# Attention and expert layer on one core: value products ahead of the projections in the last six steps, the maxima's turn, a load, a rescaling and a router step moved

### What is the reference?

```python
x = x + tanh(g_xattn[0]) * xattn(layernorm(x), ctx_1024, ctx_1024, ...)   # softmax(q k^T / 4) v, then Wo
x = x + tanh(g_ffn[0]) * ffn(layernorm(x), ...)
# ffn: logits = x @ w_router; top 2 of 8 experts, softmax over their two logits
#      expert e: silu(proj) * gate @ fc2_w[e], with proj, gate = split(x @ fc1_w[e])
#      plus silu(x @ gate_w) * (x @ up_w) @ down_w
```

### What was edited?

Five places change the order of work; no work is added or removed. The DMA queue issues pieces 4 and 5 of a group's operands ahead of `load_max` instead of behind it. GpSimd's `scale_context(5)` stands ahead of two `add_part` instead of behind them. VectorE turns the next group's maxima after the second pair of maxima in step 1 instead of after the first. TensorE issues the value products ahead of `tail` in a step, which matters where `tail` does something, in the last six steps. In the shared path the router product of sequence 2 and its row transpose stand one product later each.

```diff
@@ sync
                 if 0 < i and i + 3 < GROUPS:
                     load_group(i + 3, (0, 1))
                     sp.wait_ge(exp_done, G * (TB * i + 1))
-                    load_group(i + 3, (2, 3))
+                    load_group(i + 3, range(2, UNIT))
                 if i + 1 < GROUPS:
                     load_max(i + 1)
-                if 0 < i and i + 3 < GROUPS:
-                    load_group(i + 3, (4, 5))
@@ gpsimd
             rstd_second(0)
+            scale_context(TURNED // 2 - 2)
             add_part(TURNED, 2)
             add_part(TURNED, 3)
-            scale_context(TURNED // 2 - 2)
             rstd_second(1)
@@ vector
-                        if kt == 1 and h == 0 and i + 1 < GROUPS:
+                        if kt == 1 and h == 1 and i + 1 < GROUPS:
                             turn_max(i + 1)
@@ tensor
                     scores(kt, 3)
-                    tail(TB * i + kt - TAIL)
                     if kt:
                         values(i, kt - 1)
                     elif i:
                         values(i - 1, TB - 1)
                     if kt == 1 and i > TURNED:
                         out_transpose(i - 1)
+                    tail(TB * i + kt - TAIL)
@@ tensor
             gate_or_up(0, 2, 0)
+            gate_or_up(0, 2, 1)
             router(2)
-            gate_or_up(0, 2, 1)
+            gate_or_up(0, 3, 0)
             router_rows(2)
-            gate_up(0, 3)
+            gate_or_up(0, 3, 1)
             gate_or_up(1, 0, 0)
```

### What did one profiled run look like?

The page is one execution under the profiler, slowest core; times in us unless marked ns, Lnnn a source line. Parts: engine busy times, 40 slices in busy tenths (PEclk is TensorE's granted clock), DMA queues, the critical chain, the costliest instruction groups (busy, mean ns, idle before and its releaser), DMA issues.

```text
span 454.0 us, 8400 instructions
## 1 busy us (share of the span) xinstructions
PE 432.8 (95%) x2294; PEld 223.9 (49%) x2294; DVE 314.2 (69%) x719; ACT 267.9 (59%) x564; POOL 223.2 (49%) x345
## 2 busy tenths in 40 slices
PE   8999989999999898999988999999999999999997
PEld 8654443333333333333554464766555555555745
DVE  1884968999899898998447767555565665631674
ACT  1545459999999999999545212034666676631110
POOL 5345536777787777767542777711323323222000
PEclk9999999999999999999989999999999999999999
DMA  7779863334444444353815552322223223312921
GB/s 254 245 219 261 246 201 120 85 86 103 108 109 104 97 97 106 88 120 105 264 53 155 164 185 107 123 77 70 84 83 92 80 86 89 90 46 69 378 96 48
DMA packets 45501, 58.93 MB, mean 130 GB/s; under 512 B 12496, under 2 KB 25680, under 8 KB 45456
## 3 DMA queue, kind: packets, MB, share of 16 engines
q1 hardware_dynamic: 38864, 46.05, 35.6%
q0 software_dynamic: 4960, 10.53, 6.9%
q10 hardware_dynamic: 1632, 1.84, 1.3%
HBM read 36.35 MB, written 19.81 MB: 124 GB/s over the span
## 4 chain that ended last, share of the span: by engine, by line
PE 61%; POOL 13%; DVE 9%; issue 9%; ACT 5%; DMA 2%; POOLq 0%; ACTq 0%; DVEq 0%
PE PS L1667 11%; PE PS L1777 10%; POOL R L681 9%; PE PS L1680 6%; PE PS L1796 5%; PE PS L1502 4%; PE PS L1442 4%; PE PS L1772 3%; PE PS L1549 3%; PE PS L1389 3%; DVE nmax L941 3%; PE PS L1623 3%; ACT R L818 3%; PE PS L1791 2%; PE PS L1751 2%
## 5 line engine op out<-in xcount | busy, mean ns | idle before, releaser
L941 DVE TENSOR_REDUCE nmax<-PS 128x2 f32<-128x1024 f32 x114 | 134.1, 1210 | 12.1 <-PE PS L1389 11.8
L818 ACT ACTIVATE R<-PS 128x512 f32<-128x512 f32 x256 | 136.1, 636 | 7.3 <-PE PS L1623 6.5
L1623 PE MATMUL PS<-QK 50*128 50x512 f32 x256 | 81.4, 449 | 3.0 <-DMA QK<-mparts 1.5
L681 POOL TENSOR_TENSOR R<-R 128x512 f32<-128x512 f32 x48 | 61.8, 1287 | 40.2 <-ACT R L804 40.1
L720 POOL DMA_INDIRECT token_y<-R,dest x34 | 32.5, 956 | 86.6 <-DVE R L1272 86.3
L1502 PE MATMUL PS<-R 128*32 128x512 f32 x512 | 68.0, 604 | 0.4
L1623 PEld LDWEIGHTS PS<-QK 50*128 50x128 f32 x256 | 35.2, 184 | 62.0 <-ACT R L818 35.4
L1389 PE MATMUL PS<-QK 48*128 48x512 f32 x256 | 57.3, 436 | 8.4 <-DVE nmax L941 7.4
L804 ACT COPY R<-PS 128x512 f32<-128x512 f32 x64 | 38.8, 606 | 19.7 <-PE PS L1502 19.6
L1777 PE MATMUL PS<-R 128*128 x100 | 47.3, 596 | 0.2 <-ACT R L886 0.2
L833 ACT ACTIVATE R<-PS 128x512 f32<-128x512 f32 x16 | 9.6, 597 | 60.7 <-PE PS L1667 60.7
(11 more groups left out here) (181 smaller groups left out, 621.4 us busy)
## 6 DMA issues: line engine op xcount, KB each, us to landing
QK<-q_parts SPq DMA_DIRECT2D x96, 64.0 KB, 2.8
QK<-k_parts SPq DMA_DIRECT2D x96, 64.0 KB, 2.9
k_parts<-R SPq DMA_DIRECT2D x8, 512.0 KB, 3.8
q_parts<-R SPq DMA_DIRECT2D x8, 512.0 KB, 4.9
R<-in_fc_w_dram SPq DMA_DIRECT2D x16, 256.0 KB, 4.4
R<-token_y SPq DMA_DIRECT2D x4, 1024.0 KB, 9.0
R<-slot_x SPq DMA_DIRECT2D x25, 129.0 KB, 2.1
fc<-in_fc_w_dram SPq DMA_DIRECT2D x16, 128.0 KB
```

The source lines that it names most:

```text
L681: nc.gpsimd.tensor_tensor(OT[i % 2], OT[i % 2], PART[kt - 1], ALU.add).then_inc(summed, 1)
L818: nc.scalar.activation(PT[:, kt, j, :], PS[:, ring_bank("score", TB * i + kt, j), :], ACT.Exp).then_inc(exp_done, 1)
L941: nc.vector.tensor_reduce(nmax[:, i % 2, at:G * TB:G * TB // 2], PS[:, smax_bank(n):smax_bank(n) + 2, :], AX.X, ALU.max, negate=True).then ...
L1623: mm(PS[:, ring_bank("score", TB * i + kt, j), :], KST[g][at, h, kt * P:(kt + 1) * P], QS[g][at, h, :], start=True, stop=True).then_inc(st ...
```

### How fast was the old version?

| what | before |
|---|---|
| time, median of 3 runs | 457.19 us |
| the profiled execution: its own time, its span | 456.18 us, 454.0 us |
| TensorE (PE) busy | 432.8 us (95%) |
| VectorE (DVE) busy | 314.2 us (69%) |
| ScalarE (ACT) busy | 267.9 us (59%) |
| GpSimd (POOL) busy | 223.2 us (49%) |
| 75 to 207 us, attention: PE busy in 11 us | 9.44 to 10.61 us |
| 217 to 254 us, last six steps: PE busy | 32.30 of 37 us |
| 254 to 300 us, shared path and routing: PE busy | 45.91 of 46 us |

### What happened to the run time?

Run time went up by 2.8%.

The changed kernel takes 470.28 us (median of 10 runs, 469.02 to 473.57) against 457.61 us for the kernel before: the ratio is 1.0284, with a 95% interval of 1.0252 to 1.0317. It is slower by 2.8%. The profiled execution took 471.8 us and its span is 470.1 us, 16.1 us more than before.

A forecast was written before the change was run, and what follows sets the result against it. Mid-attention TensorE, VectorE and ScalarE were taken as nearly balanced; in the last six steps order bound TensorE. 457.2 + 7 (groups) - 4.5 (last steps), router nothing, gave about 459.5 us, range 448 to 466.

The forecast's parts named there:

- last six steps: End of attention: TensorE bound by order; waits for the rescaling and before the last transpose go, 4.5 us saved.
- the router's move: Shared path, where TensorE is busy 45.91 of 46 us: moving the router product and row transpose changes nothing.
- the first term: Attention groups: maxima land after TensorE asks in nearly every group, each 0.6 us longer, 12 groups, +7 us.
- no slack: Attention groups: the load of the maxima cannot come later unharmed; issued 0.9 us later, it lands too late.
- The turn's wait: Attention groups: VectorE loses 0.49 us per group waiting for GpSimd; removing it alone would give about 5 us.
- The prediction's own held group: Attention group whose load of the maxima was issued 4.9 us ahead of the score and held TensorE 0.68 us.
- late turn: Attention groups: the maxima turned behind one more pair, about 0.8 us later, delaying the chain to their load.
- The strongest way to the other side: Maxima land sooner with no loads following; groups give 0.4 us, last steps 4.5: about 448 us. Faster had 0.36.

### Why was the prediction right in its direction and wrong in its size?

The prediction was 459.5 us, in a range of 448 to 466 us; 470.28 us were measured. It had three terms: groups of attention 0.6 us longer, 12 times, +7 us, because the load of the maxima would land late; last six steps 4.5 us shorter; the router's move nothing. (457.2 + 7 - 4.5 is 459.7; it was rounded to 459.5.) In the traces the three are +19.5, -4.6 and +1.2 us.

**The main cause of the slowdown is the order of the operand loads and the load of the maxima in the DMA queue.** With the four operand loads put back behind the load of the maxima, and every other part of the change kept, the kernel took 457.66 us in place of 470.28, the time of the kernel before (ratio 1.0001, interval 0.9951 to 1.0052). With the turn put back alone it took 473.95 us; with loads and turn both put back 454.59 us. So the new order costs with either place of the turn. In the changed kernel TensorE stands still 20.7 us at four score products until the maxima have landed; in the kernel before it was 1.5 us at two.

**The step that failed was to mis-size the first term, by taking the lateness as the same small amount in every group: +7 us were counted, +19.5 us measured.** The prediction said that the load has no slack, added 0.9 us to its issue and left the time from issue to landing as it was. Three things differed:

- The load had slack in most groups. The prediction compared a group where it was issued 4.1 us ahead of the score and did not hold TensorE with one where it was issued 4.9 us ahead and held it 0.68 us. The 4.9 us include that wait: in both it was issued 4.1 to 4.2 us ahead of the moment when TensorE was ready, and what differed was the landing, 3.0 us after the issue in the one and 4.8 us in the other. In most other groups of the kernel before it was 2.3 to 3.0 us.
- So in the first five groups behind the start-up nothing was late, and they took 10.0 us in place of 10.6. The turn's wait was indeed worth about half a microsecond in a group: with the turn put back they took 10.5 to 10.6 us again. The maxima were issued 6.8 us after the group's first score, in place of 6.4, and landed as little as 2.3 us after their issue, with twelve loads ahead of them.
- From group 6 on, in every second group the load of the reciprocal sums holds the DMA queue until GpSimd has used the last ones, and then goes out with all twelve operand loads in one burst. The maxima came behind the burst. They were issued 8.8 to 9.1 us after the group's first score, 2.4 to 2.7 us later than before and not 0.9, landed 5.4 to 7.1 us after the issue, and TensorE stood still 4.4 to 5.9 us. The prediction's own held group was one of these; it was taken for the common case.

That it is the burst behind the reciprocal sums, and not the twelve loads as such, is seen from the early groups, where twelve loads go ahead and nothing is held. It agrees with two runs. With the load of those sums and its wait moved behind the load of the maxima, TensorE has no wait for the maxima, with twelve loads and late turn as in the change (459.94 us). With the queue held at the old place and only the 128 KB moved, the waits were 1.5 to 1.9 us (462.05 us). So both the held queue and the 128 KB ahead have a part in the 4.4 to 5.9 us. Their sizes are not separated: in both runs GpSimd gets the sums late, and the maxima are ready 0.7 to 2.9 us later in these groups than in the changed kernel.

What the prediction left out altogether is the clock. During a wait of 4.4 us the granted clock fell, and for about 5 us behind it TensorE ran at 0.50, 1.2 GHz. The group behind the wait took 11.75 us. In the run with the queue held and the 128 KB moved, the wait before the group at the same place was 1.63 us, the clock stayed at 1.00, and the group took 9.98 us; behind its three other waits, of 1.53 to 1.86 us, the clock fell too, for 3.4 us, and the groups took 11.1 us. The four groups behind the long waits make 5.0 of the +19.5 us.

**The late turn** was rightly suspected, but it is the small part. With the loads in their old order, last steps and router changed, the turn moved later gave 457.66 us and the turn in its old place 454.59, a difference of 3.1 us whose intervals just touch. The traces agree: groups 1 to 13 took 144.1 us with the later turn and 140.0 us without it, and TensorE waited 9.4 and 3.6 us for the maxima.

**The last six steps** came out as forecast, in part by luck. The two changes there, made alone, took the kernel from 458.21 to 453.22 us, -5.0 us (ratio 0.9889, interval 0.9847 to 0.9931), where 4.5 us were counted. The 2.1 us wait for the rescaling and the 0.7 us wait of the last transpose are gone, with three smaller waits for routing, 4.4 us together. But three new waits for Exp cost 1.6 us, and what makes up for them was not in the forecast: without the 2.1 us wait the clock does not fall, and the projection behind it takes 1.89 us in place of 3.65.

**The router's move** was called worth nothing, because TensorE is busy 45.91 of 46 us there. The stretch to the first down product took 35.9 us with it and 34.6 without, +1.3 us; in three other runs with it the stretch took 35.4 us. The products are the same. With the later router TensorE waits 0.79 us for the normalised rows of the next sequence and 0.30 us for a result of the routing, and it waited for neither before.

**The strongest way to the other side**, that the load lands sooner because no loads follow it, is not borne out: it landed in 2.3 us in early groups of both kernels, with operand loads right behind it in the kernel before and without them in the changed one.

By medians, adding the parts one after another to the kernel before: last steps -5.0, router +1.4, turn +3.1, order of loads +12.6, which is 458.2 to 470.3 us. These are differences of runs from two chips, and each can be off by some us; in the traces of the same runs the turn is +4.1 and the order of loads +13.7 us over groups 1 to 13.

### What carries over to other kernels?

A small transfer that an engine needs at a fixed moment belongs ahead of bulk loads in its queue, and its time to landing is counted with all that stands before it, above all what an earlier entry that waits for another engine will hold back and release in one burst. Read a schedule over its longest period, and size a delay on the instances where the transfer was already the last to arrive: here the extra load was held back in one group in two, and the others looked harmless. Slack is counted to the moment when the engine was ready, not to its late start. A busy engine says nothing on whether the order of its work can be made worse, and part of its busy time can be the same work at a lower clock.

### What did the runs show of the hardware?

The maxima, two loads of 8 KB, landed 2.3 us after their issue behind twelve 64 KB loads. With a 128 KB load ahead of those they landed 3.1 to 3.4 us after it where it had been issued 7.7 us before them, and 5.4 to 7.1 us after it where it had been held and was issued, with the twelve in one burst, 6.2 to 6.7 us before them. The completion marks were 16, 5 and 3 for a 64 KB, the 128 KB and an 8 KB load; by the page of the Trainium skill named below that is 16, 4 and 2 transfer engines. The mean DMA share from 134 to 137 us, while TensorE waited, was only 0.27 to 0.37. So a low mean share does not say that the engines a transfer needs are free. That the 2 are among the 4 is not shown by this trace, which doesn't name the engine of a packet; it is what the Trainium skill states in "DMA: Bandwidth & Descriptors", section "Why a DMA increments its semaphore by 16 and not by 1" (the lowest-numbered engines), and spreading the 128 KB over more engines wasn't tried.
